# Attention in two passes: how far the first pass runs ahead during the last unit

**Profile.** One profiled execution on the slowest core, in us unless ns is written; L12 is line 12 of the kernel. 1 busy time (PEld: TensorE's weight loads), 2 busy tenths in 40 slices (PEclk: granted clock), 3 DMA queues, 4 the chain that ended last, 5 costly groups with the idle time before them and its releaser, 6 DMA issues.

```text
span 1534.0 us, 21932 instructions
## 1 busy us (share of the span) xinstructions
PE 1414.4 (92%) x6059; PEld 704.4 (46%) x6060; DVE 893.3 (58%) x2655; ACT 508.8 (33%) x1042; POOL 452.3 (29%) x431
## 2 busy tenths in 40 slices
PE   6997999999999998899899984699999999999996
PEld 3552223333433332455455542355555555555553
DVE  4898998888788861678687864233333333333331
ACT  4662456766676677212021121011111111111110
POOL 0000000000000000000222252667777777777771
PEclk9996999999999999899899997799999999999998
DMA  7685310310320000466676752244444444444442
GB/s 219 217 237 156 80 39 4 78 43 5 68 58 4 5 5 16 135 195 180 158 174 176 180 101 50 48 67 71 69 69 69 69 69 69 69 70 70 69 69 35
DMA packets 124854, 136.81 MB, mean 89 GB/s; under 512 B 37046, under 2 KB 86590, under 8 KB 124774
## 3 DMA queue, kind: packets, MB, share of 16 engines
q1 hardware_dynamic: 101350, 96.56, 24.4%
q0 software_dynamic: 21520, 37.84, 14.4%
q10 hardware_dynamic: 1904, 1.46, 0.3%
HBM read 87.03 MB, written 48.83 MB: 89 GB/s over the span
## 4 chain that ended last, share of the span: by engine, by line
PE 72%; DVE 13%; DMA 5%; issue 5%; ACT 2%; SPq 1%; POOL 1%; ACTq 0%; DVEq 0%; POOLq 0%
PE psum L1046 28%; PE psum L1057 14%; PE psum L959 8%; PE psum L941 7%; PE psum L923 6%; PE psum L873 3%; DVE arena L1239 3%; DVE psum L1237 2%; PE psum L1029 2%; DMA xq<-xn_rows 2%; DMA xn_rows<-xg 2%; DMA attn_cur<-attn_rows 1%; PE psum L1020 1%; PE psum L944 1%; ACT arena L709 1%
## 5 line engine op out<-in xcount | busy, mean ns | idle before, releaser
L1046 PE MATMUL psum<-arena,xg_t 128*128 (+2 forms) x1648 | 520.1, 470 | 20.5 <-DVE xg_t L1209 19.9
L1046 PEld LDWEIGHTS psum<-arena,xg_t 128*128 128x128 f32 x1648 | 312.4, 195 | 182.8 <-issue 32.9
L781 ACT ACTIVATE arena<-psum 128x512 f32<-128x512 f32 (+3 forms) x640 | 303.6, 535 | 176.2 <-PE psum L941 87.3
L643 POOL DMA_INDIRECT table<-const,slot_i x64 | 62.5, 976 | 865.2 <-DVE slot_i L1424 756.1
L659 POOL DMA_INDIRECT xq<-xn_rows,quad_rows x284 | 272.2, 958 | 96.4 <-issue 88.9
L1057 PE MATMUL psum<-arena,act_t 128*128 (+3 forms) x618 | 282.5, 593 | 1.2 <-ACT act_t L809 0.7
L1239 DVE TENSOR_REDUCE arena<-psum 128x1 f32<-128x512 f32 x384 | 251.0, 685 | 30.5 <-PE psum L923 29.9
L923 PE MATMUL psum<-arena 96*128 96x512 bf16 (+3 forms) x640 | 219.1, 363 | 17.8 <-DVE arena L1237 9.6
L1320 DVE TENSOR_TENSOR act_sb<-psum,silu 128x352 f32<-128x352 f32 x103 | 54.0, 524 | 284.8 <-ACT silu L831 226.9
L941 PE MATMUL psum<-arena 99*128 99x512 bf16 (+3 forms) x640 | 215.0, 353 | 3.5 <-ACT arena L781 2.7
L831 ACT ACTIVATE silu<-psum 128x352 f32<-128x352 f32 x103 | 47.8, 464 | 466.8 <-PE psum L1046 410.5
(11 more groups left out here) (138 smaller groups left out, 894.6 us busy)
## 6 DMA issues: line engine op xcount, KB each, us to landing
arena<-qk_parts SPq DMA_DIRECT2D x48, 256.0 KB, 6.2
arena<-in_w SPq DMA_DIRECT2D x16, 704.0 KB
arena<-in_x SPq DMA_DIRECT2D x32, 256.0 KB, 4.4
x<-in_x SPq DMA_DIRECT2D x32, 256.0 KB
xn_rows<-xg SPq DMA_DIRECT2D x32, 256.0 KB
xq<-xn_rows SPq DMA_DIRECT2D x128, 64.0 KB
out_rows<-y_sb SPq DMA_DIRECT2D x32, 256.0 KB
qk_parts<-arena SPq DMA_DIRECT2D x16, 384.0 KB, 3.2
```

Source lines behind the costliest of these rows:

```text
L781: nc.scalar.activation(probs[:, at_b % PS, d * P:], psum[:, NA + at_b % NBK, 0:CH - d * P], ACT.Exp, scale=float(HD) ** -0.5).then_inc(s_e, 1)
L1046: i = nc.tensor.matmul(psum[:, bank + k % 2, 0:w], xg_t[:, k % 2, c, :], rhs, start=c == 0, stop=c == DC - 1)
```

**Old kernel.**

| | before |
|---|---|
| time, median of 3 | 1536.67 us |
| the profiled execution | 1535.9 us, span 1534.0 us |
| TensorE (PE) busy | 1414.4 us, 92% of the span |
| VectorE (DVE) busy | 893.3 us, 58% |
| ScalarE (ACT) busy | 508.8 us, 33% |
| GpSimd (POOL) busy | 452.3 us, 29% |
| chain of waits, by engine | PE 72%, DVE 13%, DMA 5%, issue 5%, ACT 2% |

**Computes.**

```python
x = x + attention(layernorm(x))      # 2 x 2048 rows of 512; 8 heads of 16; causal softmax
x = x + mixture(layernorm(x))        # a shared expert and 8 routed ones, 2 for each row

scores = jnp.einsum('bhqd,bhkd->bhqk', Q, K) * scale
scores = jnp.where(causal[None, None], -jnp.inf, scores)
attn = jax.nn.softmax(scores, axis=-1)
out = jnp.einsum('bhqk,bhkd->bhqd', attn, V)
```

**Change tried.** In the plan before, after the first unit the first pass is ahead by a fixed `lag` of 37,416 columns, until it has no items left. After the change the lead in the last unit goes by a second list of points, `ends`. They let the first pass have 32,216 columns left when chunk 12's second pass begins (as before), 10,712 when chunk 13's begins, and none when 12,840 columns of the second pass are left; before, it had none left when 37,416 were. The two passes, their items and their sizes are the same; only the order of items in the list changes.

```diff
@@ attention_plan @@
+    all_a, margin = starts[-1], to_b + to_rows
+    ends = [(starts[m], starts[m + 1] + margin) for m in range(len(chunks) - QC, len(chunks) - 1)]
+    ends = [x for x in ends if x[1] < all_a] + [(starts[-2] - margin, all_a), (starts[-1], all_a)]
+
     def target(b):
-        for (b0, a0), (b1, a1) in zip(knots, knots[1:]):
-            if b < b1:
-                return min(a0 + (a1 - a0) * (b - b0) / (b1 - b0), b + lag)
+        for of in (knots, ends):
+            for (b0, a0), (b1, a1) in zip(of, of[1:]):
+                if b0 <= b < b1:
+                    return min(a0 + (a1 - a0) * (b - b0) / (b1 - b0), b + lag)
         return b + lag
```

**Estimate beforehand.** It took TensorE to bound attention while both passes run and ScalarE the second pass alone. Chunk 12 saves 5 to 7 us, chunks 13 and 14 give back 1 to 2: about 4.7 net, so 1532.0 us, range 1528.8 to 1535.6.

**Effect.** About level: a run takes 0.39% less time than it did.

| | before | after |
|---|---|---|
| time, median of 16 runs | 1531.51 us (1526.79 to 1538.73) | 1526.53 us (1521.91 to 1533.8) |
| ratio | | 0.9961, 95% interval 0.9944 to 0.9978 |
| the profiled execution | 1535.9 us, span 1534.0 us | 1526.57 us, span 1524.5 us |
| TensorE (PE) busy | 1414.4 us | 1408.5 us |
| VectorE (DVE) busy | 893.3 us | 894.5 us |

The change makes the kernel faster, by 0.39% (0.22 to 0.56%). The kernel before, which had a median of 1536.67 us in 3 runs, has one of 1531.51 us in 16. Busy times hardly differ.

A forecast was written before the change was run, and what follows sets the result against it.

The forecast's parts named there:

- The saving of 4.7 us: Attention's last quarter, chunk 12 to the end: net gain of about 4.7 us, all on the path to the shared expert.
- 41 to 43 us for chunk 12, 5 to 7 saved: Chunk 11's output turn to chunk 12's: 48.24 us before, 41 to 43 expected as remaining first-pass columns nearly fill TensorE's gaps.
- the 39.2 us for chunk 12 alone: Chunk 12's second pass without first-pass tiles: about 39.2 us, from chunk 13's 28.99 us and 16 more tiles at 0.64.
- 1 to 2 us given back in chunks 13 and 14: Chunks 13 and 14 take in 21 first-pass tiles, mostly into gaps, and give back 1 to 2 us of the saving.
- TensorE sets the pace while both passes run: Where both passes run column for column, TensorE sets the pace: four tiles of each pass take 2.85 us.
- ScalarE binds the second pass alone: After the first pass ends, ScalarE is the bound, 8.01 us busy in 10; four second-pass tiles take 2.56 us.
- The way to the other side, masked tiles and the last maxima near the end costing 8 us: TensorE waits for masked tiles' banks and maxima; chunks 13 and 14 give back 8 us, time 1540 us; slower overall: 0.06.

**Why the prediction was right or wrong.**

The main cause: beside the second pass of chunk 12, the first of the last four chunks, the list before put 71 first-pass tiles (scores of a later chunk, whose maxima VectorE takes) beside 64 of the second pass (scores again, their exponentials by ScalarE, and the multiplication by the values), more than TensorE and, at the masked tiles, VectorE could do in the time that the second pass needs by itself. The change leaves 49 there, and the stretch, from the copy of one chunk's output to that of the next, went from 46.95 to 41.14 us. The moved tiles went into chunks 13 and 14, where TensorE had gaps, and cost 1.19 us there: 4.62 us net in the traces. Two runs took the saving apart. With VectorE taking its maxima over half of each tile's columns in the old order (29.69 us of its work in place of 41.24), chunk 12 took 45.11 us, 1.84 less; with 23 first-pass matmuls issued a second time in the new order and nothing else, it took 44.61 us, 3.47 more. So some three fifths of the 5.81 us are TensorE's time and one third VectorE's; half a microsecond is left that neither run accounts for. The 23 were not the moved tiles one for one: 21 of them, with 9,472 columns, fell into the stretch, which the change had relieved of 23 tiles with 8,832.

What the prediction said, point by point:

- **The time, 1532.0 us in a range of 1528.8 to 1535.6: wrong.** It was 1526.53 us. The step that failed is the base of the sum: "about 4.7 us" was taken from 1536.67 us, the median of three runs, and the range left 3 to 4 us on either side. In 16 runs the kernel before has a median of 1531.51 us and runs from 1526.79 to 1538.73: the three first runs stood 5.16 us above that, about as much as the whole gain. Those three differed by 2.4 us only and gave no sign of it: seven of the 16 runs took 1535 us or more, and all three were among them. From 1531.51 us the same saving gives 1526.8.
- **The saving of 4.7 us: right in size.** The two medians lie 4.98 us apart, the measured ratio of 0.9961 is 6.0 us of 1531.51 (3.4 to 8.6 by its interval), and the traces show 4.62 us in the four chunks. The rest of the 9.5 us between the two spans lies where the items are the same or nearly so: 2.84 us ahead of chunk 11's copy and 2.04 us after chunk 15's. The last section tells what those stretches do from run to run.
- **41 to 43 us for chunk 12, 5 to 7 saved: right**, at 41.14 from copy to copy (5.81 saved) and 42.44 from output turn to output turn, the mark that the forecast used (5.80 saved). In part this was luck: the 1.8 to 3.8 us allowed above the 39.2 us for chunk 12 alone were worked out from no row.
- **1 to 2 us given back in chunks 13 and 14: right**, at 0.55 and 0.64. The tiles that these chunks took in were 22 by the list, not 21.
- **TensorE sets the pace while both passes run: right for the larger part only.** Steps of full tiles kept their 2.85 us when VectorE took its maxima over half of the columns. But VectorE was ahead of TensorE on the chain at masked tiles and at a turn of the maxima (3.65 us in one place, 6.5 us in all), and the 1.84 us of its share were put down to TensorE. The sum came out even so, because the 39.2 us for chunk 12 alone were taken from measured steps, whichever engine set their length.
- **ScalarE binds the second pass alone: not so.** It was busy 22.87 of 28.99 us in chunk 13, and TensorE 25.32. Neither is full; the step of 2.56 us is a round of waits. These are TensorE's instructions in that stretch before, in order of time:

```profile
571.76 0.39 PE L941 MATMUL psum<-arena 99*128 99x512 bf16 x1 [0.26 <-ACT arena L781]
572.25 1.07 PE L959 MATMUL psum<-arena 128*32 128x512 f32 x8
573.25 0.82 PE L941 MATMUL psum<-arena 99*128 99x512 bf16 x3
574.33 0.39 PE L941 MATMUL psum<-arena 99*128 99x512 bf16 x1 [0.26 <-ACT arena L781]
```

And ScalarE's:

```profile
571.11 2.06 ACT L781 ACTIVATE arena<-psum 128x512 f32<-128x512 f32 x4 [0.50 <-PE psum L941]
573.67 1.57 ACT L781 ACTIVATE arena<-psum 128x512 f32<-128x512 f32 x3 [0.50 <-PE psum L941]
```

Once in each step ScalarE idles 0.50 us for scores, behind the multiplication by the values, and TensorE waits 0.26 us for exponentials in turn. TensorE has room in these waits. This was shown by adding 22 matmuls to the stretch in the old order: 1.46 us for all, where 23 beside chunk 12 cost 3.90. That first-pass tiles, which VectorE has to read as well, fit there too is shown by the change itself: chunk 13 took in 23 for 0.55 us.
- **The way to the other side, masked tiles and the last maxima near the end costing 8 us: it did not come about here**, but its mechanism exists. With the change taken part of the way, two turns and the last masked tiles met in chunk 13, a step there took 3.72 us with VectorE on the chain, and the chunk lost 1.59 us. The change itself spreads the turns of chunks 13, 14 and 15 over the three chunks, one each.

The Trainium skill's page "Perfetto Trace Analysis", in the section "Optimization Strategy", says that where a kernel has regimes with different most-contended engines, mixing the regimes may help; this case's traces agree in part: mixing gained 4.62 us, but TensorE was the busiest engine in both stretches (46.00 of 46.95 us, and 25.32 of 28.99), and what differed was its gaps. Its section "Identifying the Most-Contended Engine" says that matmul busy time is not a good measure of how close TensorE is to its roofline, the best that the hardware could do. No run here measures that distance; for gaps the busy time did serve, as chunk 13 had 3.67 us without a matmul and the 22 matmuls added there took up 2.20 us of them.

**What to carry to other kernels.**

Where two passes share an order and the one that is ahead runs out first, look at the step in both stretches: if it is longer with both passes (2.85 us) than with one (2.56 us) and the lone stretch has gaps on the engine that both use, let the lead shrink instead of holding it until the end. Move no more than the gaps take, and spread what stalls, here the masked tiles and the turns of the maxima, over the stretch. A gain of 0.3% can't be forecast as a time from three runs; forecast the difference, and look for marks inside the trace that repeat to hundredths of a microsecond.

**What the runs showed of the hardware.**

The stages outside attention differ from run to run by more than this change is worth, by up to 11 us on the same instructions. From chunk 15's copy to the end of the span it took 914.62 us in the trace before, 912.58 after, and 910.08, 904.71, 905.14 and 903.53 us in the four experiments. The granted TensorE clock differs along with it in places. This is the stretch from 120 to 160 us behind that copy, in the trace before and in that with matmuls added in chunk 13, which have the same items from there on (the clock is the last number but two):

```profile
739.38:779.38 40.00, 33.44 (x102) 19.10 (x101) 23.57 (x75) 7.04 (x14) 5.77 (x6) 0.87 0.72 147
```

```profile
742.37:782.37 40.00, 34.66 (x109) 19.95 (x108) 25.39 (x84) 7.66 (x15) 6.54 (x7) 0.96 0.71 160
```

The clock was 0.87 of full speed in one and 0.96 in the other. Ahead of attention it was 0.85 from 100 to 200 us in the trace before and 0.90 in that after, which reached chunk 11's copy 2.84 us sooner. What sets the clock apart there, and how much of the 11 us it explains, was not tried. In attention itself the granted clock was full in all stretches shown, and its marks repeat.
